# First feed-forward step's weight rounding placed in the last head pair of the first attention, with the third step's weights fetched at that attention's end

**Trace summary.** One profiled execution on the slowest core, in us unless ns is written; L12 is line 12 of the kernel. 1 busy time (PEld: TensorE's weight loads), 2 busy tenths in 40 slices (PEclk: granted clock), 3 DMA queues, 4 the chain that ended last, 5 costly groups with the idle time before them and its releaser, 6 DMA issues. The chain is left out here.

```text
span 2293.3 us, 38175 instructions
## 1 busy us (share of the span) xinstructions
PE 2138.9 (93%) x12318; PEld 1863.9 (81%) x12318; DVE 1556.7 (68%) x3800; ACT 1248.8 (54%) x3339; POOL 558.2 (24%) x1274
## 2 busy tenths in 40 slices
PE   5999999999999899998999999999999998489993
PEld 4899999999998678887888888888888887368882
DVE  6777777777777785434666666666666667767776
ACT  4554545455544443324666666666666666257772
POOL 1000000001001022223333333323333332144541
PEclk7999999999999899999999999999999999789997
DMA  6112112112111120002111111111112111268886
GB/s 252 65 51 79 60 54 78 46 69 72 52 64 47 57 86 1 1 1 74 47 56 47 64 56 55 46 55 46 55 51 77 46 38 38 83 230 294 293 276 256
DMA packets 74387, 195.83 MB, mean 85 GB/s; under 512 B 8448, under 2 KB 39192, under 8 KB 61488
## 3 DMA queue, kind: packets, MB, share of 16 engines
q1 hardware_dynamic: 64432, 173.60, 21.6%
q0 software_dynamic: 7680, 16.80, 2.1%
q10 hardware_dynamic: 2176, 4.19, 0.5%
HBM read 177.78 MB, written 25.17 MB: 88 GB/s over the span
## 5 line engine op out<-in xcount | busy, mean ns | idle before, releaser
L594 PE MATMUL bank<-l_wkv_hi,l_ctxT 128*128 128x256 f32 (+1 forms) x1024 | 277.0, 342 | 7.8 <-DMA l_ctxT<-ctx_split 6.0
L997 DVE TENSOR_TENSOR l_v_lo<-bank,l_v_hi 128x128 fp32r<-128x128 f32 (+1 forms) x256 | 91.5, 358 | 216.0 <-ACT l_v_hi L825 214.6
L997 DVE TENSOR_TENSOR l_pT_lo<-bank,l_pT_hi 128x512 fp32r<-128x512 f32 x256 | 174.9, 683 | 81.7 <-ACT l_pT_hi L850 81.7
L844 ACT ACTIVATE l_probs<-l_scored,l_nbias 128x256 f32<-128x256 f32 x256 | 128.2, 502 | 168.8 <-DVE l_nbias L1050 165.7
L594 PE MATMUL bank<-l_wo_hi,l_oT_hi 128*128 128x512 f32 x512 | 209.1, 408 | 1.1 <-DVE l_oT_lo L997 1.1
L594 PE MATMUL bank<-xnT_hi,l_wq_hi 128*128 128x512 f32 x512 | 209.4, 409 | 0.0
L594 PEld LDWEIGHTS bank<-l_wkv_hi,l_ctxT 128*128 128x128 f32 x1024 | 181.8, 191 | 29.1 <-issue 7.0
L594 PE MATMUL bank<-xnT_lo,l_wq_hi 128*128 128x512 f32 x512 | 201.3, 393 | 0.0
L594 PE MATMUL bank<-xnT_hi,l_wq_lo 128*128 128x512 f32 x512 | 201.1, 393 | 0.0
L594 PE MATMUL bank<-l_wo_hi,l_oT_lo 128*128 128x512 f32 x512 | 200.8, 392 | 0.0
L594 PE MATMUL bank<-l_wo_lo,l_oT_hi 128*128 128x512 f32 x512 | 200.5, 392 | 0.0
(11 more groups left out here) (287 smaller groups left out, 5935.2 us busy)
## 6 DMA issues: line engine op xcount, KB each, us to landing
l_ctxT<-ctx_split SPq DMA_DIRECT2D x64, 1024.0 KB, 4.8
moe_raw_gu<-in_L_ffn_gate_up_proj SPq DMA_DIRECT2D x32, 1024.0 KB, 6.3
moe_raw_dn<-in_L_ffn_down_proj SPq DMA_DIRECT2D x32, 512.0 KB, 5.3
l_raw_a<-in_L_xattn_Wq SPq DMA_DIRECT2D x16, 512.0 KB, 5.8
l_raw_a<-in_L_xattn_Wo SPq DMA_DIRECT2D x16, 512.0 KB, 5.7
x_sb<-in_x SPq DMA_DIRECT2D x4, 1024.0 KB, 11.1
ctx_split<-ct SPq DMA_DIRECT2D x4, 1024.0 KB, 13.7
moe_raw_gu<-moe_y_rows SPq DMA_DIRECT2D x4, 1024.0 KB, 12.1
```

The costliest lines, as they stand in the source:

```text
L594: mm = nc.tensor.matmul(out, a[x], b[y], start=(i == 0), stop=(i == n - 1))
L844: ins = nc.scalar.activation(probs[u % 2][:, t, :], src, ACT.Exp, bias=nbias[:, i:i + 1], scale=scale, accum_out=rsum[:, i:i + 1])
L997: nc.vector.tensor_tensor(pair[1], src, pair[0].bitcast(F32), ALU.subtract).then_inc(done, 1)
```

**Old kernel.**

| what | value |
|---|---|
| time, median of 3 | 2296.07 us (2296.07 to 2296.14) |
| time of the profiled execution, its span | 2295.04 us, 2293.3 us |
| TensorE matmul busy | 2138.9 us (93%) |
| VectorE busy | 1556.7 us (68%) |
| ScalarE busy | 1248.8 us (54%) |
| TensorE idle ahead of L1616, most of it until VectorE's `ffn_w` (L1471) | 9.7 us in 11 waits, the longest 4.6 us |
| ScalarE's scaling of steps 0 and 1 (L1534), four halves | 3.04 us |

**Reference program.**

```python
def _quantized_matmul(x, w, scale):
    wq = w.astype(jnp.float8_e4m3fn).astype(x.dtype)
    y = jnp.einsum('bsi,io->bso', x, wq)
    return y * scale
def _L0_ffn_ref(x, gate_w, up_w, down_w, gate_scale, up_scale, down_scale):
    gate = jax.nn.silu(_quantized_matmul(x, gate_w, gate_scale))
    up = _quantized_matmul(x, up_w, up_scale)
    fuse = gate * up
    return _quantized_matmul(fuse, down_w, down_scale)
...
x = x + _L0_xattn_ref(_layernorm(x), ctx_1024, mask_BxS2_bf1, Wq, Wk, Wv, Wo)
x = x + _L0_ffn_ref(_layernorm(x), gate_w, up_w, down_w, gate_scale, up_scale, down_scale)
```

**Patch.** The rounding of step 0 moves out of the feed-forward stage into the last head pair of the first attention. In that pair's first group ScalarE scales both halves, and VectorE makes both constants and subtracts the first half; VectorE subtracts the second half in the second group, and writes both halves of `w` in the last group. Steps 0 and 1 are fetched behind the first head pair instead of at the attention's end, and step 2 is fetched as soon as step 0 is rounded, in the attention's tail. The constants of the even steps and `w` get fixed places, so that both stages can name them. In the feed-forward stage VectorE begins with the copy of the scales and then the rounding of step 1.

```diff
@@ -391,9 +391,10 @@
-        def iterations(eng, iteration):
+        def iterations(eng, iteration, between=lambda: None):
             iteration(0)
+            between()
             with eng.Fori(1, NHG - 1) as hg:
@@ -415,6 +416,10 @@
             return isinstance(hg, int) and hg * NG + g == NHG * NG - 1
+
+        def rounding(hg, g):
+
+            return rounds is not None and isinstance(hg, int) and hg == NHG - 1 and g == 0
@@ -466,9 +471,18 @@
-            iterations(sp, iteration)
-            sp.wait_ge(ln_turned, N1)
-            following.sync(sp)
+            def load_following():
+
+                sp.wait_ge(ln_turned, N1)
+                following.sync(sp)
+
+            if rounds is not None:
+                iterations(sp, iteration, load_following)
+                for _ in rounds.load_rounded(sp, 2):
+                    pass
+            else:
+                iterations(sp, iteration)
+                load_following()
             if rows_v is not None:
@@ -911,6 +925,8 @@
                         copy_o(hg, g - 1, 1)
+                    if rounding(hg, g):
+                        rounds.scale_up(act, rounds.magic[0], 0, 0)
                     if rms:
@@ -956,6 +972,8 @@
                         next_wq(g, 0)
+                    if rounding(hg, g):
+                        rounds.scale_up(act, rounds.magic[1], 0, 1)
@@ -1195,6 +1213,10 @@
                     split_kv(hg, g, 2)
+                    if rounding(hg, g):
+                        rounds.magic_of(dve, rounds.magic[0], 0, 0)
+                    if rounding(hg, g - 1):
+                        rounds.raise_up(dve, rounds.magic[1], 0, 1)
                     split_kv(hg, g, 3)
@@ -1204,6 +1226,9 @@
                         split_p(hg, g, 1)
+                        if rounds is not None and ending(hg, g):
+                            for c in range(2):
+                                rounds.round_to(dve, rounds.magic[c], 0, c)
                         if not opening(hg, g):
@@ -1236,6 +1261,9 @@
                         biases(hg, g + 1, 0)
+                    if rounding(hg, g):
+                        rounds.raise_up(dve, rounds.magic[0], 0, 0)
+                        rounds.magic_of(dve, rounds.magic[1], 0, 1)
                     split_p(hg, g, 3)
@@ -1289,7 +1317,10 @@
     a.scale_rows = at_top("scale_rows", [2 * NF, P])
+    a.magic = [at_top(f"magic0_{c}", [P, half]) for c in range(2)]
     a.room = nc.sbuf_usable_end - top
+    a.w = nc.alloc_sbuf_tensor_at("ffn_w", [P, NF, 3 * D], F32R, offset=(nc.sbuf_base + 31) // 32 * 32)
+    a.scaled, a.magic_made, a.raised_made, a.w_ready = (k.sem(f"ffn_{n}") for n in ("scaled", "magic_made", "raised_made", "w_ready"))
     a.raw_in = [[k.sem(f"ffn_raw_in{b}_{c}") for c in range(2)] for b in range(2)]
@@ -1316,6 +1347,31 @@
+    MAGIC_FLOOR = 1.5 * 2.0 ** 14
+
+    def scale_up(act, magic, f, c):
+
+        act.wait_ge(a.raw_in[f % 2][c], 32 * (f // 2 + 1))
+        nc.scalar.activation(magic[:, :], a.raw[f % 2][c][:, :], ACT.Copy, scale=2.0 ** 20).then_inc(a.scaled, 1)
+
+    def magic_of(dve, magic, f, c):
+
+        dve.wait_ge(a.scaled, 2 * f + c + 1)
+        nc.vector.tensor_scalar(magic[:, :].bitcast(U32), magic[:, :].bitcast(U32), 0x7F800000, 0x00400000,
+                                ALU.bitwise_and, ALU.bitwise_or).then_inc(a.magic_made, 1)
+
+    def raise_up(dve, magic, f, c):
+
+        raw = a.raw[f % 2][c][:, :]
+        dve.wait_ge(a.magic_made, 2 * f + c + 1)
+        nc.vector.scalar_tensor_tensor(raw, magic[:, :], MAGIC_FLOOR, raw, ALU.max, ALU.subtract).then_inc(a.raised_made, 1)
+
+    def round_to(dve, magic, f, c):
+
+        dve.wait_ge(a.raised_made, 2 * f + c + 1)
+        nc.vector.scalar_tensor_tensor(a.w[:, f, half * c:half * (c + 1)], magic[:, :], MAGIC_FLOOR, a.raw[f % 2][c][:, :],
+                                       ALU.max, ALU.subtract).then_inc(a.w_ready, 1)
+
     y_chain = k.sem("ffn_last_y")
@@ -1330,6 +1386,16 @@
     a.load, a.sync, a.load_dsc, a.last_add_y = load, sync, load_dsc, last_add_y
+    def load_rounded(sp, f):
+
+        steps = load(sp, f)
+        for c in range(2):
+            sp.wait_ge(a.w_ready, 2 * (f - 2) + c + 1)
+            next(steps)
+            yield
+
+    a.load_rounded = load_rounded
+    a.scale_up, a.magic_of, a.raise_up, a.round_to = scale_up, magic_of, raise_up, round_to
     return a
@@ -1340,7 +1406,6 @@
     half = 3 * D // 2
-    MAGIC_FLOOR = 1.5 * 2.0 ** 14
     raw, scale_rows, raw_in, scales_in = start.raw, start.scale_rows, start.raw_in, start.scales_in
@@ -1350,8 +1415,9 @@
-        w = sb("w", [P, NF, 3 * D], F32R)
-        magic = [[sb(f"magic{b}_{c}", [P, half]) for c in range(2)] for b in range(2)]
+        w = start.w
+        sb("w_room", [P, NF, 3 * D], F32R)
+        magic = [start.magic, [sb(f"magic1_{c}", [P, half]) for c in range(2)]]
         silu = [sb(f"silu{i}", [P, GT]) for i in range(2)]
@@ -1363,7 +1429,7 @@
         scales_turned, scales_ready = sem("scales_turned"), sem("scales_ready")
-        scaled, magic_made, raised_made, w_ready = (sem(n) for n in ("scaled", "magic_made", "raised_made", "w_ready"))
+        w_ready = start.w_ready
         gate_made, up_made, silu_done, fuse_done, fz_hi, fz_split, y_made, y_chain, y_added, slot_free = (
@@ -1400,11 +1466,9 @@
             sp.sem_inc(cleared, 1)
-            for f in range(2, NF):
-                steps = start.load(sp, f)
-                for c in range(2):
-                    sp.wait_ge(w_ready, 2 * (f - 2) + c + 1)
-                    next(steps)
+            for f in range(3, NF):
+                for _ in start.load_rounded(sp, f):
+                    pass
             sp.wait_ge(w_ready, 2 * NF)
@@ -1459,17 +1523,11 @@
                 for c in pieces:
-                    dve.wait_ge(scaled, 2 * f + c + 1)
-                    v.tensor_scalar(magic[f % 2][c][:, :].bitcast(U32), magic[f % 2][c][:, :].bitcast(U32), 0x7F800000, 0x00400000,
-                                    ALU.bitwise_and, ALU.bitwise_or).then_inc(magic_made, 1)
+                    start.magic_of(dve, magic[f % 2][c], f, c)
                 for c in pieces:
-                    dve.wait_ge(magic_made, 2 * f + c + 1)
-                    v.scalar_tensor_tensor(raw[f % 2][c][:, :], magic[f % 2][c][:, :], MAGIC_FLOOR, raw[f % 2][c][:, :],
-                                           ALU.max, ALU.subtract).then_inc(raised_made, 1)
+                    start.raise_up(dve, magic[f % 2][c], f, c)
                 for c in pieces:
-                    dve.wait_ge(raised_made, 2 * f + c + 1)
-                    v.scalar_tensor_tensor(w[:, f, half * c:half * (c + 1)], magic[f % 2][c][:, :], MAGIC_FLOOR, raw[f % 2][c][:, :],
-                                           ALU.max, ALU.subtract).then_inc(w_ready, 1)
+                    start.round_to(dve, magic[f % 2][c], f, c)
@@ -1515,7 +1573,6 @@
-            round_off(0, range(2))
             dve.wait_ge(scales_turned, 1)
@@ -1529,9 +1586,8 @@
                 for c in range(2):
-                    act.wait_ge(raw_in[f % 2][c], 32 * (f // 2 + 1))
                     due(act, w_ready, 2 * (f - 2) + c + 1)
-                    nc.scalar.activation(magic[f % 2][c][:, :], raw[f % 2][c][:, :], ACT.Copy, scale=2.0 ** 20).then_inc(scaled, 1)
+                    start.scale_up(act, magic[f % 2][c], f, c)
@@ -1567,7 +1623,6 @@
-            scale_up(0)
             scale_up(1)
@@ -2333,7 +2388,7 @@
                 layernorm_stage(k, start)
-            attention_stage(k, "l0", start, w0[3], mask=mask, following=ffn, early=FIRST, early_rows=ffn.rows)
+            attention_stage(k, "l0", start, w0[3], mask=mask, following=ffn, early=FIRST, early_rows=ffn.rows, rounds=ffn)
         start = attention_start(k, None, "l1", *w1[:3], rms=True, at=nc.sbuf_base)
```

More of the change, by code:

```diff
@@ L315, in attention_start, with attention_stage @@
     return a
-def attention_stage(k, name, start, Wo, mask=None, gq=None, gk=None, following=None, rows_v=None, early=(), early_rows=(), arrears=None):
+def attention_stage(k, name, start, Wo, mask=None, gq=None, gk=None, following=None, rows_v=None, early=(), early_rows=(), arrears=None, rounds=None):
     nc, banks = k.nc, k.banks
```

**Forecast.** VectorE was taken to set the pace at the feed-forward start, 6.42 us per step, with TensorE bounding the passes behind. A 5.4 us gain minus about 0.2 us gave 2290.9 us, range 2289.0 to 2294.2.

**After the run.** About level: a run takes 0.24% less time than it did.

The kernel after takes 2290.48 us (median of 11 runs, 2289.66 to 2291.12), the kernel before beside it 2296.28 us (11 runs, 2295.45 to 2297.43). That is 5.8 us less, a ratio of 0.9976 with a 95% interval of 0.9967 to 0.9984: faster by about 0.25%.

The account below looks back on a forecast made before the run.

Parts of the forecast that it names:

- the 5.4 us of the prediction's sum: Feed-forward start: the third step's rounding begins at about 778.2 instead of 783.62, 5.4 us earlier, kept whole to the end.
- 5.2 us: Whole kernel: the predicted net gain, 5.4 us minus about 0.2 us, for a time of 2290.9 us.
- VectorE's earlier rounding: Feed-forward start: the first step's rounding leaves VectorE's chain and the second takes its place, weights ready at 777.3 us.
- TensorE's filled idle stretch: Feed-forward start: TensorE's 4.60 us wait goes, first product at about 772; no separate gain counted in the sum.
- The gating's wait: Feed-forward first step: gating no longer waits for the product's end, follows VectorE's rounding at once and takes 0.89 us.
- The third step's weights at hand: Feed-forward start: the third step's weights are already fetched when its rounding starts at about 778.2; no size given.
- The added work in the gaps: Last head pair of attention: VectorE's added 1.4 us fits 1.63 us idle, and 1.8 us fits 2.56 us.
- The allowance of 0.2 us: Last head pair of attention: ScalarE's two scalings, on an engine busy 54%, may reach TensorE, costing about 0.2 us.

**Why the prediction was right, and which of its steps were off.**

**Main cause.** In the first pass of the feed-forward stage VectorE works without a gap from the third step's rounding on, 6.41 us for each step, and TensorE waits for it. The change takes the first step's rounding out of that chain, and has the third step's weights at hand when their turn comes. The third step's constants are made 6.44 us behind the stage's first transposition instead of 11.92 us: 5.48 us, beside the 5.4 us of the prediction's sum. From there nothing is given back. The last step's weights of the pass are written at 840.20 instead of 845.09 us, and the last row statistics at the start of the second attention stand at 1069.74 instead of 1074.63 us, both 4.89 us sooner, in executions where the third constants also came 4.91 us sooner. The measured time fell by 5.8 us, and by 4.9 us in a repetition; the prediction had 5.2 us. The 95% intervals of both measurements are 4 us wide, so the time alone would not part a gain of 5.2 us from one of 5.8 us; the traces give the 5.48 us.

**VectorE's chain, not TensorE's start.** The prediction put the gain at VectorE's earlier rounding and took TensorE's filled idle stretch as no gain of its own. That held. With 4.42 us of useless VectorE work put ahead of the second step's rounding and TensorE starting as early as after the change, TensorE stood for 4.40 us at its second step, and 3.4 of the 5.8 us were gone (2294.24 us beside 2296.65 us of the kernel before).

**The gating's wait.** The gating is VectorE's multiplication of the activated gate by the up part. The prediction let it follow the rounding at once, which is 0.9 of its 5.4 us. That held too: 0.91 us of VectorE's idle time went. (The prediction also said that VectorE runs without idle time from TensorE's first product on; this 0.91 us, at 782.73 us, was the exception.) The origin of that idle time was TensorE's clock: after 4.60 us without work TensorE ran its first products at half the clock, 1.2 GHz, one each 0.43 us instead of 0.23 us. With useless products in that stretch of the kernel before, the clock stayed full, and the rounding chain came 0.99 us sooner, though TensorE had saved 2.2 us. The Trainium skill ("TensorE: Matmul & The Clock Gate", Part 1) says that the clock depends on how busy the engine has been of late. These runs agree with it: the half clock came back behind a wait of 4.40 us in the kernel after with VectorE's work put back, and behind one of 4.98 us in the kernel after without the early fetch, and the clock stayed full behind the wait of 0.80 us in the kernel after. What counts for the time is which engine waits for TensorE's result.

**The third step's weights at hand.** The prediction took this as given in half a sentence and gave it no price. It mattered a great deal: without the early fetch the kernel was only 2.8 us faster than the one before, and in its trace the stage gained 1.25 us instead of 5.48 us. An expectation of at most 0.7 us of loss, written before that run, was wrong. It had the fetch start with the stage, at about 772.5 us; it went out at 775.54 us, 3.04 us behind the transposition, because SyncE first clears the attention's semaphores, and its second half was scaled 5.75 us after its issue. With the fetch placed ahead of the clearing it went out 0.06 us ahead of the transposition, its second half was scaled 3.77 us after its issue, and the whole gain was back (2290.68 us beside 2296.05 us of the kernel before). So the tail is a good place for the fetch, but the place directly ahead of the clearing serves as well. The slower landing, 2.0 us of the delay, is not explained: another step's fetch went out right behind, but one and the same half of the fourth step, fetched alone, reached ScalarE 4.17 and 5.14 us after its issue in two executions of the kernel after. Such differences may be why the medians lose 2 to 3 us where the one trace loses 4.2 us; that trace is of one of the longer executions, 2295.96 us where the median is 2293.84 us.

**The added work in the gaps.** The prediction compared 1.4 us of VectorE's added work with an idle time of 1.63 us and 1.8 us with one of 2.56 us, and both fitted. It named no gap for the other two pieces, the first constant (0.55 us) and the second subtraction (0.95 us). They found 1.28 us of idle time each and left 0.81 and 0.42 us of it, which the prediction had not worked out. The attention's rows in the last pair are 1.63 us late before the first inserted piece, at 670.10 instead of 668.47 us, and still 1.63 us late at the last group's first score maxima, at 737.11 instead of 735.48 us, behind all pieces but the last. Behind the last one, the next row and the transposition are 0.56 and 0.57 us late, so nothing was added. The allowance of 0.2 us, for ScalarE's scaling to reach TensorE, was too high; nothing of it was seen. That the place matters was shown by running the first four operations in one piece ahead of the score maxima, where VectorE has no gap: the attention lost 3.58 us, TensorE stood for 2.33 us, and the kernel was only 2.2 us faster than before. Of the 3.58 us, 2.7 are the block's own time, back to back, and 0.5 are a longer hold by GpSimd: it held VectorE for 1.66 us in the kernel after and for 2.19 us here. The last 0.4 us came where TensorE ran at half clock behind its wait.

**The rest.** Where TensorE's half-clock stretches fall in the attention's last group differs from execution to execution, and moves the stage's start by up to 1.06 us: from the group's first score maxima to the transposition it is 35.99 and 36.22 us in the two traces without the change, and 35.16 to 35.99 us in the six with it. Where the stretches fell almost alike (granted clock 0.68, 0.50, 0.50, 0.61 and 0.62, 0.50, 0.50, 0.67 in the four windows of 2 us from 742 us), it is 35.99 us without the change and 35.97 us with it, so the change has no share in it that these traces show. Nor do the 1.63 us belong to the change: 1.36 us of them are there at the first score maxima, at 54.49 instead of 53.13 us, long before any moved operation, and a second execution of the same kernel after has 53.74 us there.

**What to carry to other kernels.**

Find the engine that has no gap in the stage, and count a move by what it takes out of that engine's chain up to the next thing it needs, not by the idle time it fills on the fastest engine. Before taking work out of a chain, look whether the data of the next link will be there: here a transfer issued behind the clearing of the attention's semaphores started 3.1 us late. Look for gaps that are longer than the work that is moved into them: here the pieces in gaps of 1.28 to 2.56 us cost nothing, and the same pieces in one block without a gap cost 3.6 us.

**What the runs showed of the hardware that was not expected.**

VectorE's operations are held up by GpSimd's. The pair of in-place subtractions (two inputs from SBUF) takes 1.82 us alone, and 2.92 us in each later step, where GpSimd runs an operation of 1.59 us; in the kernel after GpSimd's begins at 779.29 us and the pair at 779.65 us:

```profile
779.29 1.59 POOL L1482 TENSOR_TENSOR ffn_fz_lo<-ffn_silu,ffn_fz_hi 128x512 fp32r<-128x512 f32 x1 [32.97 <-ACT ffn_fz_hi L1618]
```

The rest of GpSimd's operation, from 779.65 to 780.88 us, is 1.23 us, and the pair takes 1.10 us longer, so it looks as if it waited rather than ran slower. By that estimate some 1.1 us of each 6.41 us step in this pass is VectorE waiting for GpSimd. The Trainium skill ("SBUF — State Buffer", Who interferes with whom) says that a VectorE instruction with two SBUF inputs contends with a GpSimd instruction that reads SBUF, and that whichever comes second waits until the first is done. These rows agree. An operation that reads a single small tile was held up as well: VectorE's `l_nbias` in the attention took 1.83 us instead of 0.17 beside GpSimd's operation of 2.39 us in the kernel after, and ended with it. No run here moved GpSimd's operation, so what the pass would take without it was not measured.
